# Second convolution's product in three float32r terms, and a new order of the stages on all engines

## What was changed

The copy of `bank_sh` becomes a rounding to float32r (`sh_hi`, ScalarE), and a new VectorE instruction keeps the rest (`sh_lo`). The weights `w2_centred` are split once in the same way. The product becomes the split product with 12 float32r matmuls of 256 columns in place of 4 fp32 ones. The order of the stages and their lags are written anew on all engines; TensorE's deepest lag goes from 5 to 7 and VectorE's lead from 4 to 5. The steps of ScalarE and GpSimd, reordered as well, and the declarations are left out below.

```diff
--- before.py
+++ after.py
@@ -402,7 +408,7 @@
                 i, j = g // GROUP % 2, g % GROUP
                 group_made(pe, s_rhs_ready, g)
                 group_made(pe, w_col_ready, g)
-                bank_free(g, adj_kept, e_att_ready, -5)
+                bank_free(g, adj_kept, e_att_ready, -7)
                 pe.matmul(bank_adj[:, 0:P + 2], h_t[:, i, j], s_rhs[:, i, j],
                           start=True, stop=True).then_inc(adj_done, 1)
 
@@ -445,7 +451,7 @@
 
             def conv1_aggregate(g):
                 made(pe, normed["l0"], g)
-                bank_free(g, z_split, ax_kept, -2)
+                bank_free(g, z_split, ax_kept, -3)
                 made(pe, adj_kept, g)
                 aggregate(bank_agg, x1[:, g % 2], adj_sb[:, g % 8, 0:P], KT, sx_done)
 
@@ -460,35 +466,39 @@
 
             def conv2_aggregate(g):
                 made(pe, normed["l1a"], g)
-                freed(pe, sh_kept, g, 1)
+                freed(pe, sh_split, g, 1)
                 if g == 0:
                     pe.wait_ge(rows_kept, 1)
                 aggregate(bank_sh, h[:, g % 2], s_scaled[:, g % 2], HT, sh_done)
 
             def conv2_product(g):
-                made(pe, sh_kept, g)
+                r = g % 2
+                made(pe, sh_split, g)
                 freed(pe, y_ready["l1b"], g, 1)
-                product(bank_conv2, sh_t[:, g % 2], w2_centred, HT, conv2_done)
+                if g == 0:
+                    pe.wait_ge(w2_split, 1)
+                split_product(bank_conv2[:, 0:F], [chunk(sh_hi[:, r], c) for c in range(HT)],
+                              [chunk(sh_lo[:, r], c) for c in range(HT)], w2_hi, w2_lo, conv2_done)
 
             def l2_aggregate(g):
                 made(pe, normed["l1b"], g)
...
-                bank_free(g, ax_kept, z_split, 1)
+                bank_free(g, ax_kept, z_split, 2)
                 aggregate(bank_agg, x2[:, g % 2], an_t[:, g // GROUP % 2, g % GROUP], KT, ax_done)
 
             def l2_product(g):
                 made(pe, ax_kept, g)
-                bank_free(g, y_ready["l2"], ax3_kept, -1)
+                bank_free(g, y_ready["l2"], ax3_kept, -2)
                 product(bank_l2, ax_t[:, g % 2], wl2, KT, l2_done)
 
             def l3_sources(g):
                 made(pe, wh1_ready, g)
-                bank_free(g, e_att_ready, adj_kept, 4)
+                bank_free(g, e_att_ready, adj_kept, 6)
                 pe.transpose(bank_adj[:, 0:P], wh[:, g % 2, 0:1].to_broadcast([P, P]),
                              identity[:]).then_inc(src_done, 1)
 
             def l3_aggregate(g):
                 made(pe, att_ready, g)
-                bank_free(g, ax3_kept, y_ready["l2"], 0)
+                bank_free(g, ax3_kept, y_ready["l2"], 1)
                 aggregate(bank_l2, x3[:, g % 2], att_t[:, g % 2], KT, ax3_done)
 
             def l3_product(g):
@@ -497,23 +507,23 @@
                 product(bank_l3, ax3_t[:, g % 2], wl3, KT, l3_done)
 
             def step(s):
+                stage(conv2_product, s, 5)
+                stage(adjacency, s, 0)
+                stage(l2_product, s, 6)
+                stage(conv1_aggregate, s, 3)
+                stage(l0_aggregate, s, 2)
+                stage(l3_aggregate, s, 7)
+                stage(conv2_aggregate, s, 4)
+                stage(conv1_product, s, 3)
+                if s == 3:
+                    constant_rows()
+                stage(l3_product, s, 7)
+                stage(l2_aggregate, s, 5)
+                stage(l3_sources, s, 6)
                 stage_begun(l0_project, s, 1)
-                stage(l3_aggregate, s, 5)
-                stage(l2_aggregate, s, 4)
-                stage(adjacency, s, 0)
-                stage(l3_product, s, 5)
-                stage(l2_product, s, 4)
-                stage(conv2_aggregate, s, 3)
-                stage(conv1_aggregate, s, 2)
-                stage(l0_aggregate, s, 1)
-                stage(conv2_product, s, 3)
-                stage(l3_sources, s, 4)
-                stage(conv1_product, s, 2)
-                if s == 2:
-                    constant_rows()
             l0_project(0)
             first_degree_rows()
-            run(step, 0, 5)
+            run(step, 0, 7)
 
 
         @block.scalar
@@ -569,10 +579,14 @@
                 act.activation(h[:, r], u[:, r], ACT.Relu, accum_out=y_sum["l1a"][:, r:r + 1])\
                     .then_inc(h_relu, 1)
 
-            def keep_sh(g):
+            def round_w2():
+                act.wait_ge(rows_kept, 1)
+                act.activation(w2_hi[:], w2_centred[:], ACT.Copy).then_inc(w2_rounded, 1)
+
+            def round_sh(g):
                 made(act, sh_done, g)
                 freed(act, conv2_done, g)
-                act.activation(sh_t[:, g % 2], bank_sh[:], ACT.Copy).then_inc(sh_kept, 1)
+                act.activation(sh_hi[:, g % 2], bank_sh[:], ACT.Copy).then_inc(sh_rounded, 1)
 
             def keep_ax(g):
...
@@ -714,6 +730,11 @@
                     ins = dve.tensor_scalar(w2_gamma[:, c], w2_raw[:, c], gamma_col[:, c:c + 1], None,
                                             ALU.mult)
                 ins.then_inc(w2_scaled, 1)
+
+            def split_w2():
+                dve.wait_ge(w2_rounded, 1)
+                dve.tensor_tensor(w2_lo[:], w2_centred[:], w2_hi[:].bitcast(F32), ALU.subtract)\
+                    .then_inc(w2_split, 1)
 
             def keep_rows():
 
@@ -838,6 +859,13 @@
                 dve.tensor_scalar(s_scaled[:, r], adj_sb[:, g % 8, 0:P], rstd["l1a"][:, r:r + 1], None,
                                   ALU.mult).then_inc(normed["l1a"], 1)
 
+            def split_sh(g):
+                r = g % 2
+                made(dve, sh_rounded, g)
+                freed(dve, conv2_done, g)
+                dve.tensor_tensor(sh_lo[:, r], bank_sh[:], sh_hi[:, r].bitcast(F32),
+                                  ALU.subtract).then_inc(sh_split, 1)
+
             def beta_bias(g):
 
                 s = g % 8
@@ -956,45 +984,48 @@
                     .then_inc(y_ready["l3"], 1)
 
             def step(s):
-                stage(src_weight, s, 3)
-                stage(dst_weight, s, 3)
-                stage_group_begun(edge_scale, s, -3)
-                stage(l1_residual, s, 2)
-                stage(masked, s, 3)
-                stage(means, s, 2, "l1b")
+                stage(stats_of, s, 4, "l2")
+                stage(split_z, s, 1)
+                stage(moments, s, 4, "l2")
                 stage(l0_residual, s, 0)
                 if s == 0:
                     split_w1()
+                stage(l1b_norm, s, 3)
                 stage(means, s, 0, "l0")
-                stage(means, s, 5, "l3")
-                stage(att_inv, s, 3)
+                stage(l2_bias, s, 3)
+                stage_group(masks, s, 2)
+                stage(l2_norm, s, 4)
+                if s == 2:
+                    keep_rows()
+                stage(beta_bias, s, 2)
+                stage_group_begun(count_edges, s, -3)
+                stage(src_weight, s, 4)
+                stage_group_begun(edge_scale, s, -3)
+                stage_group_begun(degree_scales, s, -4)
+                stage(dst_weight, s, 4)
+                if s == 2:
+                    split_w2()
+                stage(split_sh, s, 2)
                 if s == 1:
                     scale_w2()
                 stage(conv1_bias, s, 1)
-                stage(attention, s, 3)
-                stage(elu_sum, s, 4)
-                stage(l1b_norm, s, 2)
+                stage_group_begun(incidence, s, -4)
+                stage(elu_sum, s, 5)
+                stage(base_sum, s, 2)
+                stage(masked, s, 4)
+                stage_pair(node_scale, s, -1)
+                stage(l3_residual, s, 5)
+                stage_group_begun(degrees, s, -5)
                 stage(means, s, 1, "l1a")
-                stage_group_begun(degrees, s, -3)
-                stage_pair(node_scale, s, -1)
-                stage_group(masks, s, 2)
                 stage(l0_norm, s, 0)
-                stage_group_begun(incidence, s, -4)
-                stage_group_begun(degree_scales, s, -3)
-                stage_group(degree_ratio, s, 2)
-                stage(l2_bias, s, 2)
-                stage_group_begun(count_edges, s, -4)
+                stage(att_inv, s, 4)
+                stage_group(degree_ratio, s, -2)
+                stage(l1_residual, s, 2)
+                stage(attention, s, 4)
+                stage(means, s, 2, "l1b")
+                stage(l2_residual, s, 3)
+                stage(means, s, 5, "l3")
                 stage(scale_s, s, 1)
-                if s == 1:
-                    keep_rows()
-                stage(beta_bias, s, 1)
-                stage(l2_residual, s, 2)
-                stage(stats_of, s, 2, "l2")
-                stage(moments, s, 2, "l2")
-                stage(l3_residual, s, 4)
-                stage(base_sum, s, 1)
-                stage(split_z, s, 0)
```

(47 more changed lines are left out.)

## The program it belongs to

```python
x = _layernorm(x + _L0_gnn_ref(x, adj, L0_gnn_W), axis=-1)
x = _layernorm(x + _L1_gnn_ref(x, adj, L1_gnn_W1, L1_gnn_b1, L1_gnn_gamma, L1_gnn_beta, L1_gnn_W2, L1_gnn_b2), axis=-1)
x = _layernorm(x + _L2_gnn_ref(x, adj, L2_gnn_W, L2_gnn_b), axis=-1)
x = _layernorm(x + _L3_gnn_ref(x, adj, L3_gnn_W, L3_gnn_a), axis=-1)

def hypergraph_conv(x, adj, W, b):          # W1: 256 to 512, W2: 512 to 256
    H = (adj != 0).astype(x.dtype)
    w = adj.reshape(N, -1)[:, :C]
    xw = jnp.einsum('ncd,hd->nch', x, W)
    Dn = jnp.einsum('nce,ne->nc', H, w)
    Dn = jnp.where(Dn > 0, 1.0 / Dn, 0.0)
    Be = H.sum(axis=1)
    Be = jnp.where(Be > 0, 1.0 / Be, 0.0)
    m = Be[:, :, None] * jnp.einsum('nce,nch->neh', H, xw)
    out = Dn[:, :, None] * jnp.einsum('nce,neh->nch', H, m)
    return out + b
# layer 1
h = jax.nn.relu(hypergraph_conv(x, adj, W1, b1))
h = layer_norm(h, gamma, beta)
y = hypergraph_conv(h, adj, W2, b2)
return y + x
```

## Baseline

| what | value |
|---|---|
| median of 3 runs | 678.36 us (677.0 to 679.38) |
| the profiled execution's own time | 675.69 us |
| its span | 673.8 us |
| PE busy | 640.9 us (95%) |
| DVE busy | 592.5 us (88%) |
| ACT busy | 461.3 us (68%) |
| POOL busy | 293.5 us (44%) |
| mean granted TensorE clock | 0.986 |

### Profiler output for the unedited kernel

One profiled execution on the slowest core, in us unless ns is written; L12 is line 12 of the kernel. 1 busy time (PEld: TensorE's weight loads), 2 busy tenths in 40 slices (PEclk: granted clock), 3 DMA queues, 4 the chain that ended last, 5 costly groups with the idle time before them and its releaser, 6 DMA issues.

```text
span 673.8 us, 15026 instructions
## 1 busy us (share of the span) xinstructions
PE 640.9 (95%) x3420; PEld 518.0 (77%) x3420; DVE 592.5 (88%) x2485; ACT 461.3 (68%) x1492; POOL 293.5 (44%) x483
## 2 busy tenths in 40 slices
PE   5999999999999999999999999999999999999972
PEld 3778878878788877878888877877888788888751
DVE  4689999999999989999999999999999999998863
ACT  3356767767776767767776777777767777777753
POOL 2244434544444444544545444454544434453221
PEclk9999999999999999999999999999999999999995
DMA  8220301112030211202122120211213021200001
GB/s 296 83 95 2 85 28 48 63 48 95 1 107 36 80 64 47 95 1 80 64 57 85 45 98 1 80 63 49 95 29 114 1 79 64 80 1 32 1 1 63
DMA packets 18087, 41.44 MB, mean 61 GB/s; under 512 B 4304, under 2 KB 4816, under 8 KB 18000
## 3 DMA queue, kind: packets, MB, share of 16 engines
q1 hardware_dynamic: 18000, 40.48, 18.1%
HBM read 32.05 MB, written 8.42 MB: 60 GB/s over the span
## 4 chain that ended last, share of the span: by engine, by line
PE 87%; DVE 6%; issue 4%; POOL 1%; ACT 1%; DMA 1%; DVEq 0%; SPq 0%; POOLq 0%; ACTq 0%
PE bank_conv L442 17%; PE bank_l L442 16%; PE bank_sh L436 9%; PE bank_agg L436 8%; PE bank_l L413 6%; PE bank_l L431 4%; PE bank_l L436 4%; PE bank_conv L413 4%; PE bank_l L414 4%; PE bank_l L416 4%; PE bank_conv L416 4%; PE bank_conv L414 4%; PE bank_adj L406 2%; PE bank_adj L486 1%; DVE x L690 1%
## 5 line engine op out<-in xcount | busy, mean ns | idle before, releaser
L442 PE MATMUL bank_l<-wl,ax_t 128*128 128x256 f32 x512 | 130.7, 397 | 1.2 <-ACT ax_t L580 0.7
L442 PE MATMUL bank_conv<-w_centred,sh_t 128*128 128x256 f32 x512 | 125.7, 388 | 0.9 <-ACT sh_t L575 0.9
L1021 POOL TENSOR_TENSOR rstd_l<-var_eps_l,minus_half 128x1 f32<-128x1 f32 x192 | 108.7, 575 | 14.8 <-ACT squares_l L614 9.7
L442 PEld LDWEIGHTS bank_conv<-w_centred,sh_t 128*128 128x128 f32 x512 | 92.0, 189 | 24.1 <-ACT sh_t L575 14.2
L442 PEld LDWEIGHTS bank_l<-wl,ax_t 128*128 128x128 f32 x512 | 87.4, 190 | 23.4 <-ACT ax_t L580 15.4
L1046 POOL TENSOR_TENSOR xt_lo<-xt_in,xt_hi 128x256 fp32r<-128x256 f32 x64 | 47.9, 749 | 116.3 <-ACT xt_hi L551 116.3
L1014 POOL TENSOR_TENSOR var_eps_l<-mean_var_l,eps_col 128x1 f32<-128x1 f32 x64 | 19.2, 299 | 135.8 <-DVE mean_var_l L673 135.8
L575 ACT ACTIVATE sh_t<-bank_sh 128x512 f32<-128x512 f32 x64 | 38.2, 597 | 57.0 <-PE bank_sh L436 57.0
L436 PEld LDWEIGHTS bank_sh<-s_scaled,h 128*128 128x128 f32 x512 | 63.6, 191 | 14.6 <-DVE s_scaled L838 12.0
L1021 POOL TENSOR_TENSOR rstd_l1a<-var_eps_l1a,minus_half 128x1 f32<-128x1 f32 x64 | 42.1, 657 | 70.3 <-ACT squares_l1a L614 69.4
L436 PE MATMUL bank_sh<-s_scaled,h 128*128 128x128 f32 x512 | 70.5, 281 | 2.1 <-DVE w_centred L725 1.0
(11 more groups left out here) (109 smaller groups left out, 1681.0 us busy)
## 6 DMA issues: line engine op xcount, KB each, us to landing
x_in<-in_x_nodes SPq DMA_DIRECT2D x16, 512.0 KB, 4.3
out_x<-out_st SPq DMA_DIRECT2D x16, 512.0 KB, 4.8
xt_in<-in_x_feats SPq DMA_DIRECT2D x15, 512.0 KB, 3.3
a_in<-in_adj_rows SPq DMA_DIRECT2D x16, 256.0 KB, 2.7
at_in<-in_adj_cols SPq DMA_DIRECT2D x16, 256.0 KB, 2.9
deg_row<-degrees_dram SPq DMA_DIRECT2D x15, 256.0 KB, 3.9
w_raw<-in_w_t SPq DMA_DIRECT2D x2, 512.0 KB, 6.4
w_raw<-in_w_t SPq DMA_DIRECT2D x2, 256.0 KB, 3.3
```

Of the source, the lines that this page charges most:

```text
L442: mm = pe.matmul(psum[:, 0:F], chunk(stationary, c), w[:, c], start=(c == 0), stop=(c == n - 1))
L1021: pool.tensor_tensor(rstd[n][:, r:r + 1], var_eps[n][:, r:r + 1], minus_half[:], ALU.pow).then_inc(rstd_ready[n], 1)
```

## Timing with the edit

Faster: a run takes 6.5% less time than it did.

| kernel | time | ratio to before, 95% interval |
|---|---|---|
| before | 678.19 us | |
| changed | 633.98 us (633.8 to 634.53, 4 runs) | 0.935 (0.9332 to 0.9367) |

A forecast was written before the change was run, and what follows sets the result against it. The prediction took TensorE to bound the kernel before and VectorE after the change. Its terms summed as 678 - 5 + 8 + 1 = about 682 us, slightly slower, range 670 to 697.

The forecast's parts named there:

- TensorE bounds the kernel before: Steady part before the change: TensorE taken as the bound, busy 99.78 of 100 us, VectorE 92.74.
- Twelve float32r matmuls take 1.4 us a graph and the fp32 product 1.8: Second convolution's product on TensorE: twelve matmuls about 0.12 us apart, 1.4 us a graph against 1.8, 0.4 us less.
- 26 us off TensorE's work: Shorter product of the second convolution: 64 x 0.4 = 26 us less on TensorE.
- The new subtraction costs VectorE 0.62 us a graph: New 128x512 subtraction out of PSUM on VectorE: 0.62 us a graph, 64 x 0.62 = 40 us.
- VectorE has 0.7 us idle in a step of 9.7: VectorE's idle 7.3% of a step, 45 us over 64 graphs, nearly all filled by the new subtraction.
- 5 us off the run is the most that can come out: VectorE's step without idle time: 9.0 + 0.62 = 9.6 us, 5 us less over the run.
- The 8 us that it added for gaps that stay: Small gaps on VectorE left despite the new orders: 0.12 us a step, 8 us back over the run.
- VectorE becomes the bound: After the change: new work fills nearly all VectorE's idle time, while TensorE would need only 9.3 us a step.
- Two more stages lengthen start and end by 1 us: Longer pipeline's start and end: perhaps 0 to 4 us more, taken as 1.
- The way to the other side: VectorE practically without gaps, longer pipeline free: step 9.65 us, about 673 us; chance of over 0.3% faster 0.35.

## Looking back

### Why the prediction was wrong

The main cause of the 44 us is the new order of the stages with its longer lags, not the cheaper product. With the new order and the old fp32 product the kernel took 640.1 us, 37.4 less than before. The split product takes another 6.1 us off it. In the old order the split product made the kernel 36.6 us slower (714.1 us).

**TensorE bounds the kernel before, since it is busy 99.78 of 100 us: wrong.** Records of TensorE, whose ends the profile models, overlap by 0.16 us at nearly every place (a record of 0.28 us is followed by the next start after 0.12), and a wait shorter than that leaves no gap. With nothing but the order and the lags changed, TensorE was busy 100.00 us of 100 and put out 576 records where it had put out 541, 6% more. The distances fit a loop that set the step, the time per graph, at 9.89 us: TensorE waited for banks and operands that VectorE frees and makes, and VectorE for products and for GpSimd's powers. Moving the residual of layer 0 forward on VectorE in the old order took TensorE's wait at the projection away and brought it back at the attention (678.95 us, no gain), which fits the loop but doesn't prove it. The Trainium skill says this of TensorE in "Perfetto Trace Analysis", section "Identifying the Most-Contended Engine": matmul busy time is a poor measure of how near a kernel is to its limit, and one should go by the rate of useful work and by the busy share of the weight loads instead. The rows agree on the weight loads: they were busy 81.31 of 100 us before, 88.12 with the order alone, 87.92 after.

**Twelve float32r matmuls take 1.4 us a graph and the fp32 product 1.8: right in size.** The twelve took 1.41 us, the fp32 product 1.80 before. **That this takes 26 us off TensorE's work: near.** Against the fp32 product in the new order (1.72 us) it is 0.31 us a graph, 20 us.

**The new subtraction costs VectorE 0.62 us a graph: right.** It took 0.61.

**VectorE has 0.7 us idle in a step of 9.7, so with 9.0 us of work and 0.62 more it needs at least 9.6 us, and 5 us off the run is the most that can come out: this is the step that failed.** The 9.0 us were read as work from the busy share of 92.74%. With the order alone changed, the same VectorE instructions were busy 92.79% of a step of 9.25 us, which is 8.6 us. (The 9.7 is the distance of two starts; the mean step is 9.89, which would make the busy time 9.2. This slip did not decide the outcome.) In these traces a VectorE record runs on after the next start where the next instruction does not need its result (the next one starts 0.34 us after the layer-2 statistics, whose record is 0.42 us long), and where the neighbour does need it the tail counts as busy (0.46 us, with a record of 0.43). 256 columns cost about 0.33 us before an independent neighbour and 0.45 before a dependent one. The new order parts four such pairs: the residual of layer 2 and its statistics, the statistics and their aggregate, the layer-2 norm and the node scores, the residual of layer 0 and its means. That is 0.47 us a graph by the distances. Two of them put together again, with all lags left as they are, cost 12.9 us (646.9 us against 634.0), near the 64 x 0.23 = 15 us of their distances. In all, VectorE's step without the new subtraction fell from 9.89 to 8.53 us, 1.36 us, where the forecast allowed the 0.7 us of visible idle time and no more. The 8 us that it added for gaps that stay, 0.12 us a step, were about half of what stood: 0.25 us (VectorE busy 97.24 of 100 us after the change).

**VectorE becomes the bound: half right.** With three quarters of the subtraction left out the kernel took 622.6 us, with three of the twelve matmuls left out 627.6 us. Either engine freed gives 6 to 11 us and then the other holds: VectorE needs about 9.06 us, TensorE about 8.95, of a step of 9.14.

**Two more stages lengthen start and end by 1 us: too small.** The time ahead of the first and behind the last start of the first convolution's bias instruction on VectorE, which comes once a graph, was 20.6 + 30.2 us before and is 25.4 + 30.8 us now, 5 us more. It does not decide the outcome.

**The way to the other side, 673 us through a step of 9.65 us,** had the right direction and the wrong size, because it also kept 9.0 us as a floor. (By the forecast's own sum 673 us belongs to a step of 9.6 us; 9.65 gives 675.)

What stays open is how the 37 us divide. Of the 1.36 us that VectorE's step lost, the four pairs hold 0.47 and the layer-0 norm 0.26. Much of the rest lies where its next instruction waited for another engine (0.21 us behind the second layer's bias sum, 0.14 ahead of the layer-2 norm, 0.12 ahead of the second convolution's residual), which the new order and the longer lags took away. Neither were order and lags tried apart, nor the new orders of the single engines, and only two of the four pairs were tried. The norm's 0.26 us come from a collision: before, GpSimd's 128x512 multiplication (1.68 us, once in four graphs) lay over it, and its record took 1.50 us in place of 0.41. Moving that multiplication in the old order put it onto the node scores (1.80 us in place of 0.42) and made the kernel 16 us slower, but it also made VectorE wait longer for GpSimd, so the collision's share was not measured by itself.

### What to carry to other kernels

A busy share near 100% on TensorE, or above 90% on VectorE, is an upper bound of the work, not the work: take the distance from start to start of each instruction at its shortest, behind an independent neighbour, add these up, and only that sum comes near a floor. Before pricing a change by busy plus extra, look for dependent neighbours and for stages in which one engine's order waits for another's within the same step; a reordering that parts them can be worth more than the arithmetic it comes with. An extra hop put between two stages in an order that has no room for it can cost more than the change gains: here 0.9 us of waiting a graph against 0.3.

### What the runs showed of the hardware

- A dependent neighbour on VectorE costs about 0.12 us more than an independent one for 256 columns (0.45 against 0.33 us from start to start), in a record that is 0.41 to 0.43 us long in both cases. With two such pairs put together again in 64 steps the kernel took 12.9 us more.
- float32r matmuls of 256 columns, each with its own weight load, start 0.117 us apart in a row of twelve. In the old order, where the row stands behind an fp32 stage and a wait, the four of its first term took 0.57 us in place of 0.47: the first record is 0.39 us long and the next starts 0.22 us after it. Which of the two makes it longer is not shown.
- A VectorE instruction can be held for nearly the whole of a GpSimd one: 1.80 us in place of 0.42 beside a GpSimd multiplication of 1.51 us that began at the same 0.01 us. The Trainium skill, "SBUF — State Buffer", section "Who interferes with whom", says that a VectorE instruction with two SBUF inputs contends with a GpSimd instruction that reads SBUF, and that the port pair which they share is an exclusive lock. The node scores (x and a weight row) and the sum of x and the bias row have two such inputs, and both were held in these traces (1.80 in place of 0.42 us, and 0.91 in place of 0.42 beside a GpSimd subtraction of 0.76 us). The layer-0 norm, with one such input and a mean and a scale for each partition, was held as well (1.50 in place of 0.41).
